# Half-filled chunk as one gate-and-up operand, alternated VectorE work, and last down products that begin on the high part

### Which function is being tuned?

```python
def _mlp(x, gw, uw, dw):
    return jax.nn.silu(x @ gw.T) * (x @ uw.T) @ dw.T
x = hidden_states.reshape(B * S, H)                    # H = 128
rw = _route(x, gate_w, gate_bias)                      # top 8 of E = 64 experts, by groups
expert_out = jax.vmap(lambda gw_, uw_, dw_: _mlp(x, gw_, uw_, dw_))(Wg, Wu, Wd)   # I = 88
routed = jnp.einsum('eth,te->th', expert_out, rw)
shared = _mlp(x, Sg, Su, Sd)                           # 2 * I = 176 hidden rows
out = (routed + shared).reshape(B, S, H)
```

### Which lines change?

Five things. (1) Chunk 1's gate and up columns are placed side by side as one operand of 128 columns (64 gate, 64 up), so its half step is three matmuls and not six; the 64 gate rows of the result go through silu into partitions 64 to 127, partitions 0 to 63 of the factor are set to zero, and the down weights' 64-row halves are exchanged to fit. The first weight transfer is split in four for that, and the splitting of chunk 1 leaves out its middle third. (2) ScalarE takes the experts' second high part ahead of a copy of the residual, and TensorE does half step 11 ahead of the second logits. (3) VectorE alternates low parts with routing products in a step that has two of each, and GpSimd's first low part of a step goes ahead of the weights'. (4) For the last four chunks TensorE begins the two products of the high part without waiting for the low part. (5) The last chunk's low part is made by VectorE alone.

```diff
 NC = SC + RC
+REST = SC - 1
 CH = 3 * P
...
 HS = 208
+ENDING = 4
 NH = 5
...
 
+        def parts(v, i):
+
+            return v.rearrange("p (k c) -> p k c", k=3)[:, 0::2, :] if i == REST else v
+
+        def staged_in(i):
+
+            return 16 * (i // PC // NSTAGE) + 16 + (3 * 16 if i // PC % NSTAGE == 0 else 0)
+
         def w_of(kind, p):
...
 
-            for i in range(NP):
+            rest = REST * CH
+            sp.dma_start(w_stage[:, 0, 0:rest + HALF], wall_d[:, 0:rest + HALF]).then_inc(w_in[0], 16)
+            sp.dma_start(w_stage[:, 0, rest + HALF:rest + P], wall_d[:, rest + P:rest + P + HALF]).then_inc(w_in[0], 16)
+            for half in range(2):
+                sp.dma_start(w_stage[P - HALF - HALF * half:P - HALF * half, 0, rest + 2 * P:rest + 3 * P],
+                             wall_d[HALF * half:HALF * half + HALF, rest + 2 * P:rest + 3 * P]).then_inc(w_in[0], 16)
+            for i in range(1, NP):
                 if i >= NSTAGE:
...
                 at = w_at(i)
-                pool.tensor_tensor(w_lo[:, at], staged(i), w_hi[:, at].bitcast(F32), ALU.subtract).then_inc(wlo_ready, 1)
+                pool.tensor_tensor(parts(w_lo[:, at], i), parts(staged(i), i), parts(w_hi[:, at].bitcast(F32), i), ALU.subtract).then_inc(wlo_ready, 1)
 
...
             for e in STEPS:
+                lows = [p for p in due(e, LOW) if p < NC - 1]
+                for p in lows[0:1]:
+                    hidden_low(p)
                 for i in splits_at(e):
                     low_part(i)
-                for p in due(e, LOW):
+                for p in lows[1:]:
                     hidden_low(p)
...
             def high_part(i):
-                act.wait_ge(w_in[i // PC % NSTAGE], 16 * (i // PC // NSTAGE) + 16)
+                act.wait_ge(w_in[i // PC % NSTAGE], staged_in(i))
                 if i >= NW:
                     act.wait_ge(down_done, i + 1 - NW)
-                act.activation(w_hi[:, w_at(i)], staged(i), ACT.Copy).then_inc(whi_ready, 1)
+                act.activation(parts(w_hi[:, w_at(i)], i), parts(staged(i), i), ACT.Copy).then_inc(whi_ready, 1)
 
...
                     act.wait_ge(half_a, i - 1)
-                act.activation(s_t[i % 2][:, 0:L], half_ps[i][:, 0:L], ACT.Silu).then_inc(half_s, 1)
+                gate = half_ps[i][:, 0:L]
+                if i % SPLIT == REST:
+
+                    act.activation(s_t[i % 2][0:HALF, 0:L], gate[0:HALF, :], ACT.Copy, scale=0.0)
+                    act.activation(s_t[i % 2][HALF:P, 0:L], gate[0:HALF, :], ACT.Silu).then_inc(half_s, 1)
+                else:
+                    act.activation(s_t[i % 2][:, 0:L], gate, ACT.Silu).then_inc(half_s, 1)
 
...
                 if i == 9:
+                    experts_high(1)
                     keep_x2(1)
-                    experts_high(1)
                 if i == 10:
...
                 s = i // SPLIT
-                dve.tensor_tensor(a_t[i % SPLIT][:, s * L:s * L + L], half_ps[i][:, L:2 * L], s_t[i % 2][:, 0:L], ALU.mult).then_inc(half_a, 1)
+                up = half_ps[i][:, 0:L] if i % SPLIT == REST else half_ps[i][:, L:2 * L]
+                dve.tensor_tensor(a_t[i % SPLIT][:, s * L:s * L + L], up, s_t[i % 2][:, 0:L], ALU.mult).then_inc(half_a, 1)
 
...
                     dve.wait_ge(down_done, q - NH + 1)
-                tt(h_lo[q % NH][:, HS:TB], h_t[q % NT][:, HS:TB], h_hi[q % NH][:, HS:TB].bitcast(F32), ALU.subtract).then_inc(lov_ready, 1)
+                own = slice(HS if q < NC - 1 else 0, TB)
+                tt(h_lo[q % NH][:, own], h_t[q % NT][:, own], h_hi[q % NH][:, own].bitcast(F32), ALU.subtract).then_inc(lov_ready, 1)
+
+            def weighted(p):
+                if p < SPLIT:
+                    dve.wait_ge(half_a, SPLIT + p + 1)
+                else:
+                    dve.wait_ge(a_ready, p - SPLIT + 1)
+                if p >= NT:
+                    dve.wait_ge(lop_ready, p - NT + 1)
+                    dve.wait_ge(lov_ready, p - NT + 1)
+                if p < SC:
+                    dve.tensor_copy(h_t[p % NT], a_t[p % NA]).then_inc(h_ready, 1)
+                else:
+                    dve.wait_ge(rwT_ready, 1)
+                    tt(h_t[p % NT], a_t[p % NA], rw_ps[:, :], ALU.mult).then_inc(h_ready, 1)
 
...
                 take(routing, (e > 0) + (e in TWICE))
-                for p in due(e, LOW):
-                    hidden_low(p)
-                for p in due(e, 0):
-                    if p < SPLIT:
-                        dve.wait_ge(half_a, SPLIT + p + 1)
-                    else:
-                        dve.wait_ge(a_ready, p - SPLIT + 1)
-                    if p >= NT:
-                        dve.wait_ge(lop_ready, p - NT + 1)
-                        dve.wait_ge(lov_ready, p - NT + 1)
-                    if p < SC:
-                        dve.tensor_copy(h_t[p % NT], a_t[p % NA]).then_inc(h_ready, 1)
-                    else:
-                        dve.wait_ge(rwT_ready, 1)
-                        tt(h_t[p % NT], a_t[p % NA], rw_ps[:, :], ALU.mult).then_inc(h_ready, 1)
+                lows, fresh = due(e, LOW), due(e, 0)
+                for k in range(max(len(lows), len(fresh))):
+                    for p in lows[k:k + 1]:
+                        hidden_low(p)
+                    for p in fresh[k:k + 1]:
+                        weighted(p)
                 if late(e):
...
                 own = slice(s * L, s * L + L)
-                for kind in range(2):
+                for kind in range(1 if p == REST else 2):
                     ins = three(half_ps[i][:, kind * L:kind * L + L], w_of(kind, p), x3_hi[:, own], x3_lo[:, own], True, True)
...
             experts_input(1)
-            half_step(10)
+            half_steps(10, SPLIT)
             logits_of(1)
-            half_step(11)
 
...
                 for p in due(e, DOWN):
-                    pe.wait_ge(lop_ready, p + 1)
-                    pe.wait_ge(lov_ready, p + 1)
-                    three(down_ps[:, :], w_of(2, p), h_hi[p % NH][:, :], h_lo[p % NH][:, :], p == 0, p == NC - 1).then_inc(down_done, 1)
+                    wk, hi, lo = w_of(2, p), h_hi[p % NH][:, :], h_lo[p % NH][:, :]
+                    if p >= NC - ENDING:
+                        pe.wait_ge(hhi_ready, p + 1)
+                    else:
+                        pe.wait_ge(lop_ready, p + 1)
+                        pe.wait_ge(lov_ready, p + 1)
+                    pe.matmul(down_ps[:, :], wk[0], hi, start=p == 0, stop=False)
+                    pe.matmul(down_ps[:, :], wk[1], hi, start=False, stop=False)
+                    if p >= NC - ENDING:
+                        pe.wait_ge(lov_ready, p + 1)
+                        if p < NC - 1:
+                            pe.wait_ge(lop_ready, p + 1)
+                    pe.matmul(down_ps[:, :], wk[0], lo, start=False, stop=p == NC - 1).then_inc(down_done, 1)
 
...
```

### What did one profiled run look like?

How to read it: one execution, slowest core, us unless ns; L and a number is a source line. 1 busy time by engine, 2 the same in 40 slices (tenths; PEclk the granted TensorE clock), 3 DMA queues, 4 the chain that set the end, 5 groups by cost and what they waited for, 6 DMA issues and landing times.

```text
span 140.9 us, 2592 instructions; the slowest of 8 cores (139.1 to 140.9 us)
## 1 busy us (share of the span) xinstructions
PE 133.5 (95%) x715; PEld 109.8 (78%) x715; DVE 118.1 (84%) x275; ACT 96.4 (68%) x201; POOL 95.9 (68%) x139
## 2 busy tenths in 40 slices
PE   5989999999999899899999999999999999999990
PEld 4656777888998799588878888888888888888850
DVE  2673699779668359969999999999999999999962
ACT  0449894286576965577988885977797689766520
POOL 4449465747696870087669999879878978784340
PEclk9999999999999999999999999999999999999999
DMA  4876703400743430006105425233213000000002
GB/s 86 172 224 157 308 15 110 110 3 19 194 126 112 125 103 0 0 10 189 27 0 137 117 88 149 74 112 111 62 58 112 0 0 0 0 2 5 2 2 74
DMA packets 5633, 11.26 MB, mean 80 GB/s; under 512 B 882, under 2 KB 2418, under 8 KB 5618
## 3 DMA queue, kind: packets, MB, share of 16 engines
q1 hardware_dynamic: 4768, 10.04, 25.5%
q10 hardware_dynamic: 850, 1.05, 2.5%
HBM read 10.82 MB, written 0.26 MB: 79 GB/s over the span
## 4 chain that ended last, share of the span: by engine, by line
PE 72%; DVE 13%; issue 4%; POOL 4%; ACT 3%; POOLq 1%; DVEq 0%; ACTq 0%
PE bank L966 17%; PE bank L968 16%; PE bank L967 16%; PE bank L931 4%; PE bank L977 4%; PE bank L978 4%; DVE arena L748 3%; POOL arena L421 2%; DVE arena L916 2%; PE bank L1071 2%; DVE arena L853 1%; POOL h_lo L431 1%; PE bank L1062 1%; PE bank L1007 1%; ACT L556 1%
## 5 line engine op out<-in xcount | busy, mean ns | idle before, releaser
L369 POOL TENSOR_TENSOR w_lo<-w_stage,w_hi 128x384 fp32r<-128x384 f32 x46 | 47.4, 1042 | 23.5 <-ACT w_hi L463 22.5
L966 PE MATMUL bank<-x_hi,w_hi 128*128 128x512 f32 (+1 forms) x116 | 41.3, 356 | 0.7 <-DVE arena L748 0.7
L968 PE MATMUL bank<-x_lo,w_hi 128*128 128x512 f32 (+1 forms) x116 | 40.1, 345 | 0.0
L967 PE MATMUL bank<-x_hi,w_lo 128*128 128x512 f32 (+1 forms) x116 | 40.0, 345 | 0.0
L599 ACT ACTIVATE h_hi<-arena 128x512 fp32r<-128x512 f32 x46 | 28.6, 633 | 13.7 <-DVE arena L916 11.0
L431 POOL TENSOR_TENSOR h_lo<-arena,h_hi 128x208 fp32r<-128x208 f32 x46 | 31.4, 693 | 7.3 <-ACT h_hi L599 7.1
L916 DVE TENSOR_TENSOR arena<-arena,bank 128x512 f32<-128x512 f32 x44 | 28.7, 675 | 0.0
L895 DVE TENSOR_TENSOR h_lo<-arena,h_hi 128x304 fp32r<-128x304 f32 x46 | 28.2, 637 | 0.3 <-ACT h_hi L599 0.3
L966 PEld LDWEIGHTS bank<-x_hi,w_hi 128*128 128x128 f32 x116 | 21.9, 189 | 4.7 <-issue 1.6
L853 DVE TENSOR_TENSOR arena<-bank,arena 128x512 f32<-128x512 f32 x34 | 23.1, 679 | 1.4 <-PE bank L968 1.4
L968 PEld LDWEIGHTS bank<-x_lo,w_hi 128*128 128x128 f32 x116 | 21.9, 189 | 2.7
(11 more groups left out here) (149 smaller groups left out, 163.8 us busy)
## 6 DMA issues: line engine op xcount, KB each, us to landing
w_stage<-in_wall SPq DMA_DIRECT2D x23, 384.0 KB, 3.8
arena<-in_wc SPq DMA_DIRECT2D x2, 192.0 KB, 6.6
arena<-in_wc ACTq DMA_DIRECT2D x1, 384.0 KB, 8.2
arena<-in_wc ACTq DMA_DIRECT2D x1, 256.0 KB, 7.2
arena<-in_x SPq DMA_DIRECT2D x1, 128.0 KB, 3.3
arena<-in_x ACTq DMA_DIRECT2D x1, 128.0 KB, 3.6
arena<-in_wc ACTq DMA_DIRECT2D x1, 128.0 KB, 6.0
arena<-in_mo SPq DMA_DIRECT2D x2, 64.0 KB, 6.0
```

The source lines that it names most:

```text
L369: pool.tensor_tensor(w_lo[:, at], staged(i), w_hi[:, at].bitcast(F32), ALU.subtract).then_inc(wlo_ready, 1)
L966: pe.matmul(o, wk[0], hi, start=first, stop=False)
L967: pe.matmul(o, wk[1], hi, start=False, stop=False)
L968: return pe.matmul(o, wk[0], lo, start=False, stop=final)
```

### How long did it take before?

| What | Value |
|---|---|
| time, median of three runs | 142.57 us |
| the profiled execution's own time | 142.68 us |
| its span, slowest of 8 cores (139.1 to 140.9) | 140.9 us |
| TensorE busy, 0 to 30 / 30 to 45 / 45 to 61 us | 27.58 / 14.70 / 14.71 us |
| TensorE and VectorE busy, 61 to 75 us | 14.00 and 12.64 us |
| TensorE and VectorE busy, 75 to 130 us | both without a gap |
| TensorE and VectorE busy, 130 to 135 us | 5.00 and 5.00 us |
| TensorE and VectorE busy, 135 to 141 us | 2.55 and 1.79 us |
| chain that ended last | TensorE 72%, VectorE 13%, GpSimd 4%, ScalarE 3% |
| granted TensorE clock | 1.00 of full speed up to 135 us |

### What was predicted before the run?

A TensorE-to-VectorE chain bounds it to about 60 us, then TensorE almost without gap and VectorE gapless from 75 to 135 us; 142.57 - 0.36 - 0.65 = 141.56 us, predicted 141.5 us, range 140.8 to 142.3 us.

### Did it help?

Change in run time: +0.56%.

The changed kernel took 143.33 us (median), the kernel before 142.47 us in the runs beside it: ratio 1.0056, 95% interval 1.0032 to 1.0079. It is slower by about 0.8 us, where 1.0 us less was forecast. The ratio leaves out one execution of six that took 157.58 us, with granted clocks down to 0.83. The profiled execution took 143.33 us with a span of 141.6 us (before: 142.68 and 140.9 us).

The account below looks back on a forecast made before the run.

Parts of the forecast that it names:

- The step that failed: From 75 to 135 us: alternation moves VectorE's order but not its work, no gaps to fill on either engine; counted 0.
- The risk: Alternated low parts meet GpSimd's more often: 0.05 us on each of 46, 2.3 us, giving 143.9 us; slower, chance 0.08.
- The first gain: Left-over chunk's first half step, ahead of the scan's last output products: three fewer products at 0.12 us, 0.36 us gained.
- The half step moved into the 0.60 us gap ahead of the logits: Half step 11 fills TensorE's idle gap, but routing still waits for ScalarE's table load and sigmoid; counted as nothing.
- the second shortened half step: Left-over chunk's second half step, spent while VectorE waits for routing sums and works through the routing; counted as nothing.
- The second gain: At the end: VectorE's unshared last low part ends 0.2 us earlier, high products before it give 0.45 us; together 0.65 us.
- ScalarE's added zeroing copies: Copies on ScalarE, a like one taking 0.37 us, were to fall into its idle time.
- the first weight transfer in four pieces: The split first weight transfer was to come well before its use.

### Why was the prediction wrong?

The forecast was 141.5 us, by 0.36 us at the front and 0.65 us at the end; the kernel took 143.33 us, against 142.47 us before.

**The cause of the slowdown.** VectorE's low parts (subtractions, both inputs in SBUF, of what a value's high part leaves) and GpSimd's subtractions hold each other up: one taken alone lasts 0.46 us, one begun while GpSimd is in a weights' low part 1.20 us. The new orders of low parts on the two engines (VectorE's alternated with routing products, GpSimd's first one ahead of the weights') make them meet at worse moments, and the mean low part rose from 637 to 677 ns, 1.6 us over 46 of them once the widened last one (0.2 us) is taken off. From 75 us to its last routing product VectorE has no slack, and the stretch from 61 us to that product grew from 73.05 to 74.74 us. With both orders undone and all else of the change kept, it was 73.06 us and the kernel took 141.36 us, 0.78% less than before the change. With GpSimd's late subtractions cut to 8 columns, old and new orders both took 141.11 us.

**The step that failed** was the price of the new orders: that alternation "moves VectorE's order but not its work, and neither engine has gaps to fill there: 0". That no work moves and no gap is filled was right, but it does not give zero. VectorE's full busy row from 75 to 135 us was read as work; about 46 x (637 - 483) ns = 7 us of it was waiting for GpSimd, by the mean with GpSimd's subtractions cut, and how much waiting there is hangs on the order. The profile before had this to see: VectorE's low part had a mean of 637 ns, but 460 to 480 ns in the last steps, where GpSimd has little to do, and GpSimd's own took 0.84 us there beside VectorE's and 0.55 us alone.

**The risk** was named with its mechanism (alternated low parts meet GpSimd's more often) and a price of 2.3 us; measured were 1.7 us. With a chance of 0.08 for slower by over 0.5% it was held far too unlikely. It was also described as if VectorE's alternation alone carried it, and GpSimd's new order had no term in the sum. With only VectorE's order undone the ratio to the kernel before was 1.0064, with only GpSimd's undone 1.0108 (1.007 without one time that lies apart): either new order is enough. With GpSimd's new order alone, GpSimd is first at each meeting of two low parts with two from 90 to 125 us, and VectorE's pair takes 1.60 us each time; with the old orders that took turns with 1.20 us. With VectorE's new order alone, one low part in six begins during a weights' low part and takes 1.20 us.

**The first gain held.** Dropping three of six 256-wide products in the early half step, at 0.12 us each, was to bring 0.36 us ahead of the scan's last products. From the scan's mask product to the second 512-column product the time fell from 41.75 to 41.35 us. Between that half step's first product and the scan's next one it fell from 0.90 to 0.55 us. The half step moved into the 0.60 us gap ahead of the logits, and the second shortened half step, were counted as nothing; no separate run was made of them, but the whole front leaves them 0.04 us.

**The second gain held.** The last low part on VectorE alone and the high products ahead of it were to bring 0.65 us. From the last routing product to the final addition it was 3.31 us before, 2.66 us after, and the low part took 0.69 us where 0.7 us was estimated. The two parts of the sum were 0.2 us for its earlier end and 0.45 us for the high products; 0.25 and 0.40 us were measured.

**ScalarE's added zeroing copies and the first weight transfer in four pieces** cost nothing that can be seen: with both orders undone the gain was 0.0078 x 142.4 = 1.1 us, the sum that had been forecast for the rest of the change (1.0 us).

### What carries over to other kernels?

An engine that is busy without a gap is not for that reason full of work: compare one instruction's mean with its shortest, and where they differ look for what overlaps the long ones. Where VectorE's operations have two SBUF inputs and GpSimd works on SBUF beside them, their relative timing is part of VectorE's cost, so a reordering of either has a price even if it moves no work, and with two orders changed together neither one undone alone need show which was to blame. The remedy that follows from these rows, but was not run, is to keep such pairs apart, or to have one operand in PSUM, as the products had that kept their 0.68 us beside GpSimd.

### What did the runs show of the hardware?

- VectorE's subtraction of 128x304 with both inputs in SBUF took 0.46 us alone and up to 1.21 us behind a GpSimd subtraction; it ended 0.34 us after GpSimd's did. Its 128x512 product with one input in PSUM took 0.68 us beside GpSimd, and 0.69 us on average with GpSimd's subtractions cut.
- Being first by 0.02 to 0.04 us decides: VectorE's pair of low parts took 1.20 us when VectorE was, 1.60 us when GpSimd was.
- The meetings lock into a repeating pattern, of 9.46 us with six low parts before and 9.75 us after, so that one changed order costs the same again in each period and not now and then.
